# Two expert layers around an attention layer: slot chunks of 3, 4 and 3 tiles instead of 2, and constant products in TensorE's waits

**Profile.** One profiled execution on the slowest core, in us unless ns is written; L12 is line 12 of the kernel. 1 busy time (PEld: TensorE's weight loads), 2 busy tenths in 40 slices (PEclk: granted clock), 3 DMA queues, 4 the chain that ended last, 5 costly groups with the idle time before them and its releaser, 6 DMA issues.

```text
span 1096.2 us, 21094 instructions
## 1 busy us (share of the span) xinstructions
PE 1022.1 (93%) x7922; PEld 992.3 (91%) x7922; DVE 777.3 (71%) x2326; ACT 414.0 (38%) x830; POOL 649.4 (59%) x638
## 2 busy tenths in 40 slices
PE   5959999999999999599999999579999999999996
PEld 4849999999999999489999999569999999999996
DVE  7895877777777777455666655677777787787874
ACT  5623222222223222167777776422223222222221
POOL 5217777667776675344444444267766766777754
PEclk9858999999999999889999999679999999999998
DMA  8646334344343321430101111154443343432210
GB/s 269 197 140 133 110 117 113 112 108 112 112 115 111 91 78 60 132 119 25 41 33 40 40 39 40 58 114 123 120 110 98 92 130 111 117 98 76 66 56 23
DMA packets 73748, 106.40 MB, mean 97 GB/s; under 512 B 21918, under 2 KB 54690, under 8 KB 73584
## 3 DMA queue, kind: packets, MB, share of 16 engines
q0 software_dynamic: 23680, 56.62, 18.7%
q1 hardware_dynamic: 49968, 48.45, 14.7%
HBM read 81.98 MB, written 37.95 MB: 109 GB/s over the span
## 4 chain that ended last, share of the span: by engine, by line
PE 86%; DVE 7%; issue 2%; POOL 2%; ACT 1%; DMA 1%; POOLq 0%; SPq 0%; DVEq 0%
PE bank L589 41%; PE bank L602 20%; PE bank L682 8%; PE bank L695 7%; PE bank L571 3%; PE bank L534 2%; PE bank L555 1%; PE bank L525 1%; POOL slots L399 1%; PE bank L667 1%; DVE idx L952 1%; DVE stats L933 1%; PE bank L704 1%; DVE slots L976 0%; POOL slots L383 0%
## 5 line engine op out<-in xcount | busy, mean ns | idle before, releaser
L589 PE MATMUL bank<-xT,w_hl 128*128 128x256 f32 x3840 | 521.9, 286 | 2.9 <-DVE xT L1055 2.9
L589 PEld LDWEIGHTS bank<-xT,w_hl 128*128 128x128 f32 x3840 | 485.5, 193 | 3.7 <-DVE xT L1055 3.7
L821 ACT ACTIVATE act<-bank 128x256 f32<-128x256 f32 x320 | 122.6, 383 | 523.3 <-PE bank L589 523.3
L602 PE MATMUL bank<-w_hl,m_ring 128*128 128x256 f32 x1920 | 282.9, 283 | 0.9 <-DVE m_ring L1110 0.9
L602 PEld LDWEIGHTS bank<-w_hl,m_ring 128*128 128x128 f32 x1920 | 253.1, 192 | 2.0 <-DVE m_ring L1110 1.7
L1106 DVE TENSOR_TENSOR act<-act,bank 128x256 f32<-128x256 f32 x320 | 133.6, 418 | 138.7 <-ACT act L821 136.3
L391 POOL DMA_INDIRECT slots<-normed_tokens,rows_in x144 | 146.4, 1016 | 45.2 <-issue 37.3
L1110 DVE TENSOR_TENSOR m_ring<-act,m_ring 128x256 fp32r<-128x256 f32 x320 | 136.6, 427 | 10.9
L501 POOL TENSOR_TENSOR sqsum<-sqsum,sq 128x512 f32<-128x512 f32 x56 | 74.3, 1326 | 107.7 <-ACT sq L893 107.5
L416 POOL DMA_INDIRECT token_sums<-slots,rows_out x80 | 88.4, 1105 | 48.3 <-DVE slots L1127 24.9
L1108 DVE CAST m_ring<-act 128x256 fp32r<-128x256 f32 x320 | 108.2, 338 | 11.0
(11 more groups left out here) (134 smaller groups left out, 966.1 us busy)
## 6 DMA issues: line engine op xcount, KB each, us to landing
normed_tokens<-xn SPq DMA_DIRECT2D x16, 516.0 KB, 3.8
w_raw<-in_L_ffn_W_in SPq DMA_DIRECT2D x32, 256.0 KB, 3.2
w_raw<-in_L_ffn_W_in SPq DMA_DIRECT2D x16, 384.0 KB, 3.3
w_raw<-in_L_ffn_W_out SPq DMA_DIRECT2D x16, 384.0 KB, 3.2
x<-in_L_attn_inputs SPq DMA_DIRECT2D x8, 512.0 KB, 7.9
out_x<-x SPq DMA_DIRECT2D x8, 512.0 KB, 2.9
x<-token_sums SPq DMA_DIRECT2D x7, 512.0 KB, 7.2
slots<-normed_tokens,rows_in POOLq DMA_INDIRECT x160, 3.5
```

Source lines behind the costliest of these rows:

```text
L589: mm = nc.tensor.matmul(bank[s % 4][:, half * SW:(half + 1) * SW], w_in_hl[:, (q // CPE) % 2, a, kt, f0:f0 + P], xT[:, q % 2, c, kt, 0:SW] ...
L602: mm = nc.tensor.matmul(bank[4 + q % 2][:, sl * D:(sl + 1) * D], m_ring[:, s % 4, a, sl * P:(sl + 1) * P], w_out_hl[:, q // CPE, c, ft, :] ...
L821: nc.scalar.activation(m_act[:, s % 4, :], bank[s % 4][:, 0:SW], ACT.Gelu).then_inc(gelu_done, 1)
```

**Timings so far.**

- median of three runs: 1097.53 us (1097.5 to 1098.16)
- profiled execution: 1098.02 us, span 1096.2 us
- busy: TensorE, VectorE, GpSimd, ScalarE: 1022.1, 777.3, 649.4, 414.0 us
- matmul lines: L589 first product, L602 second, L682 scores, L695 values: 521.9, 282.9, 104.0, 101.5 us
- chain that ended last: PE 86%, DVE 7%, issue 2%, POOL 2%

**Task.**

```python
x = x + 0.5 * moe(layernorm(x))        # 8 experts, 2 of them per token
x = x + attention(layernorm(x))        # 1024 fixed keys and values
x = x + 0.5 * moe(layernorm(x))        # the same weights again

def moe(xf):
    probs = softmax(xf @ Wg)                       # (4096, 8)
    top_vals, top_idx = top_k(probs, 2)
    # every expert takes its first C = 1280 (token, choice) pairs, first choices first
    keep = position_in_expert < C
    gates = top_vals * keep; gates /= max(gates.sum(-1), 1e-9)
    a, g = split(slots @ W_in[e], 2)               # 256 -> 2 x 512
    out = (gelu(a) * g) @ W_out[e]                 # 512 -> 256
    return sum over both choices of gate * out

def attention(h):
    g = gelu(h @ keys.T)                           # (4096, 1024)
    return (g / norm(g) * sqrt(1024)) @ values
```

**Modification.**

- An expert's ten tiles are worked in three chunks of 3, 4 and 3 tiles. A first product is 12 matmuls of 384 or 512 columns, a second one 9 or 12 of 256.
- Each half of a first product has a bank of its own (two steps go round four banks); the transposes of a chunk fill banks 6 and 7. The second products of every chunk use banks 4 and 5, two tiles in each, so a chunk waits for the adds of the chunk before. Part of the transposed slots and of the hidden ring lies in the space of val.
- A chunk's slots are gathered into the buffer of the chunk three before it, once that one's gates are picked; two chunks (before: four) are loaded ahead. GpSimd stores a chunk's sums and then loads those of the next.
- The values are loaded and split after layer 0 and not during it; the weights of layer 1 wait for that.
- keep_busy: matmuls of constants into unused banks, in TensorE's order outside the expert layers.

```diff
-SW = 256
-IN_BUFS = 5
+TILES = (3, 4, 3)
+OFF = (0, 3, 7)
+AHEAD = 2
-CPE = CAP // SW
+CPE = len(TILES)
+SPLIT_STEPS = {2: 0, 4: 1, 6: 2, 8: 3}
+FILLED = {0: 4, 1: 4, 5: 4, 6: 6, 7: 12}
...
 def pair(i, last):                       # GpSimd
     for q in range(PAIR):
         b, j = divmod(q, CPE)
-        if not (last and q + 4 >= PAIR):
-            load_slots(i, q + 4)
-        if j == 0:
-            all_stored_before(i, q)
-            load_sums(i, q)
-        if j < CPE - 1:
-            if j:
-                rows_free(i, q + 1)
-            load_sums(i, q + 1)
-        pool.wait_ge(result_added, i * PAIR + (layer * LAYER_CHUNKS + q + 3))
+        chunk = i * PAIR + (layer * LAYER_CHUNKS + q)
+        if not (last and q + CPE >= PAIR):
+            pool.wait_ge(gate_picked, chunk + 1)
+            load_slots(i, q + CPE)
+        pool.wait_ge(result_added, chunk + 3)
         store_sums(i, q)
+        if not (last and q + 1 == PAIR):
+            n, p = (i, q + 1) if q + 1 < PAIR else (i + 1, 0)
+            if p % CPE == 0:
+                all_stored_before(n, p)
+            else:
+                rows_free(n, p)
+            load_sums(n, p)
...
+def keep_busy(n, dst):                   # TensorE
+    for _ in range(n):
+        nc.tensor.matmul(dst[:], before[:], iota_lo[:, 0, :, :].rearrange("p n t -> p (n t)"), start=True, stop=True)
...
 def front(i, s, last=False):             # TensorE
...
-        for half in range(2):
+        if done >= 2:
+            pe.wait_ge(hid_done, done - 1)
+        for half, ready in enumerate((first_half, first_done)):
...
-                    mm = nc.tensor.matmul(bank[s % 4][:, half * SW:(half + 1) * SW],
-                                          w_in_hl[...], xT[:, q % 2, c, kt, 0:SW],
+                    mm = nc.tensor.matmul(bank[2 * (s % 2) + half][:, 0:width(q)],
+                                          w_in_hl[...], xT_of(q, c)[:, kt, 0:width(q)],
...
 def back(i, s):                          # TensorE
     pe.wait_ge(hid_ready, i * STEPS + (layer * LAYER_STEPS + s + 1))
-    if ft == 0:
-        pe.wait_ge(result_added, i * PAIR + (layer * LAYER_CHUNKS + q + 1))
-    for sl in range(SL):
+    for sl in range(TILES[q % CPE]):
+        if ft == 0 and sl == 0 and chunk:
+            pe.wait_ge(pair_added, chunk)
+        if ft == 0 and sl == 2 and chunk:
+            pe.wait_ge(result_added, chunk + 2)
...
 pe.wait_ge(keyT_ready, 2 * KT)
+keep_busy(14, bank[0])
 experts(0)
...
-lna_transposes(0, 0, (xT_ready, LAYER_CHUNKS))
+pe.wait_ge(xT_ready, KT * LAYER_CHUNKS)
+keep_busy(48, RT)
+lna_transposes(0, 0, None)
...
 def back(i, s):                          # VectorE
-    for q in range(PAIR):
-        if s == q * FT + (FT + 1 if q % CPE == 0 else FT - 1):
-            add_result(i, q)
+    q, ft = divmod(s, FT)
+    if ft == FT - 1:
+        add_result(i, q)
```

More of the change, by code:

```diff
@@ L97, in macaron_kernel @@
         sqsum = sb("sqsum", [P, 2, CW])
-        slots = sb("slots", [P, IN_BUFS * SL * DR + 2 * SL * D])
+        slots = sb("slots", [P, ST_E * DR + 2 * MAX_SL * D])
         pcol = sb("pcol", [P, 1])
@@ L143, in macaron_kernel @@
         bank = [ctx.enter_context(nc.psum_tensor(f"bank{i}", [P, 512], F32)) for i in range(8)]
-        rows = slots[:, 0:IN_BUFS * SL * DR].rearrange("p (a d) -> p a d", d=DR)
-        io = slots[:, IN_BUFS * SL * DR:].rearrange("p (a d) -> p a d", d=D)
+        rows = slots[:, 0:ST_E * DR].rearrange("p (a d) -> p a d", d=DR)
+        io = slots[:, ST_E * DR:].rearrange("p (a d) -> p a d", d=D)
         marks_b = slots[:].bitcast(BF16)[:, 0:MARKS * MARK_COLS].rearrange("p (m n) -> p m n", m=MARKS)
@@ L161, in macaron_kernel @@
         keep = sq[:, 1, 3 * ST_ALL + 3 * T:3 * ST_ALL + 5 * T].rearrange("p (k t) -> p k t", k=K)
-        slot_in = [rows[:, SL * b:SL * (b + 1), :] for b in range(IN_BUFS)]
-        sum_rows = [io[:, SL * b:SL * (b + 1), :] for b in range(2)]
-        val_raw = (act[:, 2:ACTS, :].rearrange("p a (s d) -> p (a s) d", d=D), sqsum[:].rearrange("p a (s d) -> p (a s) d", d=D))
+        slot_in = [rows[:, OFF[j]:OFF[j] + TILES[j], :] for j in range(CPE)]
+        sum_rows = [io[:, MAX_SL * b:MAX_SL * (b + 1), :] for b in range(2)]
+        val_raw = w_raw[:, 0:ST * D].rearrange("p (s d) -> p s d", s=ST)
         w_flat = w_hl[:].rearrange("p b h n -> p (b h n)")
@@ L172, in macaron_kernel, with xT_of, m_of, width @@
         TP, RT = bank[6], bank[7]
+        val_flat = val[:].rearrange("p h s d -> p (h s d)")
+        def xT_of(q, h):
+            if q % 2 == 0:
+                return xT[:, h, :, :]
+            return val_flat[:, h * KT * CW:(h + 1) * KT * CW].rearrange("p (k n) -> p k n", k=KT)
+        def m_of(s, h):
+            return m_ring[:, s % 3, h, :] if s % 3 < 2 else val_flat[:, (2 * KT + h) * CW:(2 * KT + h + 1) * CW]
+        def width(q):
+            return TILES[q % CPE] * P
+        def rows_before(q):
+            return 16 * sum(TILES[p % CPE] for p in range(q % 2, q, 2))
         x_loaded = [sem(f"x_loaded{c}") for c in range(CH)]
@@ L189, in macaron_kernel @@
         gate_masked, gate_picked = sem("gate_masked"), sem("gate_picked")
-        gate_loaded = [sem(f"gate_loaded{q}") for q in range(4)]
+        gate_loaded = [sem(f"gate_loaded{q}") for q in range(AHEAD)]
         x_back = [sem(f"x_back{c}") for c in range(CH)]
@@ L199, in macaron_kernel @@
         w_hi, w_split = sem("w_hi"), sem("w_split")
-        slot_loaded = [sem(f"slot_loaded{b}") for b in range(IN_BUFS)]
+        slot_loaded = [sem(f"slot_loaded{j}") for j in range(CPE)]
         slot_stored = [sem(f"slot_stored{b}") for b in range(2)]
@@ L287, in add_gates @@
                     sp.wait_ge(xn_stored[b], 16 * (CH // XN + (layer * CH // 2 if b >= 2 else 0)))
-                for q in range(4):
-                    sp.wait_ge(slot_loaded[q], 32 * (layer * 2 * NPAIR + 1))
+                for q in range(AHEAD):
+                    sp.wait_ge(slot_loaded[q], 16 * TILES[q] * (layer * 2 * NPAIR + 1))
                 sp.dma_start(gates_v, half_gate[:]).then_inc(gates_added, 16)
@@ L293, in _ @@
                 store_xn(r)
-                if r == 6:
-                    for h in range(2):
-                        sp.dma_start(val_raw[h], val_v[:, h * (ST // 2):(h + 1) * (ST // 2), :]).then_inc(val_loaded, 16)
                 if r == 3:
@@ L379, in load_first @@
                 def load_first(q):
-                    for s in range(SL):
-                        n = q * SL + s
+                    for s in range(TILES[q]):
+                        n = OFF[q] + s
                         nc.gpsimd.indirect_dma_start(
@@ L387, in load_slots @@
                 def load_slots(i, q):
-                    for s in range(SL):
-                        col = (2 * i + q // CPE) * ST_E + q % CPE * SL + s
+                    for s in range(TILES[q % CPE]):
+                        col = (2 * i + q // CPE) * ST_E + OFF[q % CPE] + s
                         nc.gpsimd.indirect_dma_start(
-                            out=slot_in[q % IN_BUFS][:, s, :], out_offset=None, in_=xnorm,
-                            in_offset=bass.IndirectOffsetOnAxis(ap=rows_in[:, col:col + 1], axis=0)).then_inc(slot_loaded[q % IN_BUFS], 16)
+                            out=slot_in[q % CPE][:, s, :], out_offset=None, in_=xnorm,
+                            in_offset=bass.IndirectOffsetOnAxis(ap=rows_in[:, col:col + 1], axis=0)).then_inc(slot_loaded[q % CPE], 16)
                 def load_gates(q):
-                    for s in range(SL):
-                        n = q % CPE * SL + s
+                    for s in range(TILES[q]):
+                        n = OFF[q] + s
                         nc.gpsimd.indirect_dma_start(
@@ L453, in experts @@
                 pool.wait_ge(gates_stored, 16 * (layer + 1))
-                for q in range(4):
-                    pool.wait_ge(slot_loaded[q], 32 * (layer * 2 * NPAIR + 1))
+                for q in range(AHEAD):
+                    pool.wait_ge(slot_loaded[q], 16 * TILES[q] * (layer * 2 * NPAIR + 1))
                     load_gates(q)
-                pool.wait_ge(gates_added, 16 * (layer + 1))
                 if layer == 1:
                     pool.wait_ge(sums_stored, 16 * CH)
+                all_stored_before(0, 0)
+                load_sums(0, 0)
+                pool.wait_ge(gates_added, 16 * (layer + 1))
+                load_slots(0, 2)
                 for i in range(NPAIR - 1):
@@ L565, in slot_transposes @@
                     chunk = i * PAIR + (layer * LAYER_CHUNKS + q)
-                    pe.wait_ge(slot_loaded[q % IN_BUFS], i * (32 * PAIR // IN_BUFS) + 32 * (layer * LAYER_CHUNKS // IN_BUFS + q // IN_BUFS + 1))
-                    if not isinstance(chunk, int) or chunk:
-                        pe.wait_ge(xT_ready, chunk)
+                    j = q % CPE
+                    pe.wait_ge(slot_loaded[j], 16 * TILES[j] * (i * 2 + layer * 2 * NPAIR + q // CPE + 1))
+                    if chunk:
```

(122 more changed lines are left out.)

54 lines of the change are left out of this document (33 added, 21 removed).

**Forecast.** TensorE was taken to bound the expert layers, chains through other engines at half clock the stretch between. Terms -12 - 7 + 2 + 10 = -7 us gave 1090.5 us, range 1066 to 1114.

**After the run.** The kernel now needs 3.4% more time.

The changed kernel takes 1133.8 us (1130.71 to 1138.92, four runs) against 1097.51 us in the same session: a ratio of 1.0337, interval 1.0309 to 1.0365. It became 36 us slower, where 7 us faster was forecast.

What follows compares the result with a forecast made beforehand.

Steps and rivals of the forecast that it cites:

- Wider products save 12 us: First products in the expert layers: one set of 384, 512 and 384 columns costs 584 ns instead of 600, 768 times.
- Of an expert's three boundaries between chunks one waits 0.6 us for the adds, 10 us in all, the other two come out even: Before a chunk's second products: VectorE needs 3.8 us against TensorE's 3.2 us of work; 0.6 us wait, 16 times, adds 10 us.
- Both layers wait for three gathers in place of two, 2 us: Start of both expert layers: first transposes wait for three gathers instead of two, adding 2 us together.
- The rival: sums loaded after the store hold up every boundary, 1118 us: GpSimd's late sums cost 0.8 us at 48 boundaries, 38 us instead of 10, giving 1118 us; chance of slower 0.33.
- Constant products warm the clock and give 7 us: Starts of both expert layers and attention: constant matmuls recover work lost to the slow clock, 8 us at most, 7 taken.

**Why the prediction was wrong.**

The main cause: the change brought three orders of work that make engines wait, and they cost 43 us together. With all three mended, and nothing else, the kernel took 1090.44 us in place of 1133.8, 0.8% under the 1098.9 us of the kernel before. Each was also mended alone: the slots of a layer's third chunk gathered before the gates, 1122.24 us; a chunk's sums loaded before the chunk before is stored, 1121.72 us; VectorE's adds ahead of the low parts of the slots after next, 1117.34 us.

Point by point:

- *Wider products save 12 us.* Right in kind, and too small. Products of 384 and 512 columns start 174 and 229 ns apart, so a set (two of 384 columns and one of 512) takes 2 x 174 + 229 = 577 ns in place of 600, and 768 sets save 18 us. The Trainium skill (TensorE: Matmul & The Clock Gate, section "Back-to-back issue gap") states N / 2.4 + 2.5 ns at full clock for an isolated product of N columns, by estimate 162.5 and 216 ns; the rows here, of products in a stream, are above both, and the measurement decides.
- *Of an expert's three boundaries between chunks one waits 0.6 us for the adds, 10 us in all, the other two come out even.* The wait at the one boundary was there and mis-sized: 0.62 us stands in the trace, and with VectorE's adds made first the distance between the transposes around it shrank by 0.87 us. The other two did not come out even: their distances shrank by 0.29 and by up to 0.31 us. That makes 1.2 to 1.5 us an expert, 19 to 23 us for 16, and the kernel with the adds made first took 16.5 us less. This alone ate the 18 us that the products saved: an expert took 45.57 us after the change and 45.35 before.
- *Both layers wait for three gathers in place of two, 2 us.* This held for the first chunk: from the first gather to the first product 7.78 and 8.04 us in place of 6.86 and 6.83. What was missed is the third chunk. Two chunks were loaded ahead in place of four, the third queued on GpSimd behind seven gathers of gates and three of sums, and TensorE stood 6.31 us in the one layer and 6.45 in the other; behind the first of these waits its clock was 0.50. The sum had no term for it; with three chunks gathered ahead the kernel took 11.6 us less.
- *The rival: sums loaded after the store hold up every boundary, 1118 us.* The wait was right and its place wrong. Inside a layer the load is in time: with the sums loaded before the store, layer 0 took 374.39 us in place of 374.55. At the end of a layer there is no next chunk to hide it, and the last adds waited 6.35 and 6.37 us. The prediction's own sum had no term for the ends; with the sums loaded before the store the kernel took 12.1 us less.
- *Constant products warm the clock and give 7 us.* This failed in its mechanism. The constants end too early: in front of attention 9.84 us before TensorE's next work, in front of the layers 4.45 and 3.45 us before it. In all three places the first products behind the wait ran at a granted clock of 0.50 (92.06 to 96, 489.46 to 492 and 744 to 748 us), the lower of the two levels. A layer's first twelve products of 384 columns took 4.00 us, as they did without any constants (4.01 and 3.89 us), against 2.09 at full clock. With the three orders mended the kernel takes 1090.44 us with the constants and 1088.74 us without any. What they give in the routing of layer 1 (1.2 us between the first scores and the first gather) they lose in front of layer 0, whose first product came at 89.12 us with them and at 87.13 without. Nor was the 8.53 us of attention's first 24 products before the change a fixed price of a cold clock: they took 7.44 us in the run without constants, and 7.11 to 8.39 us in six profiled executions with them. No run shows what constants would give that last to the end of a wait.

The kernel with the three orders mended took 1090.44 us, next to the forecast of 1090.5 us for the change. That is chance: in it the products save 18 us in place of 12, and the constants give nothing in place of 7.

What stays open is the first 92 us: the profiled execution after the change began its gathers 6 us later than before. Without the constants in the routing they began at 78.7 us, but the median did not move (1134.08 us), and with them the start varied from 78.3 to 87.1 us between the profiled executions of five kernels.

**What to carry to other kernels.**

When chunks get wider and fewer are kept ahead, write down for the first, the second, the third and the last chunk of a loop what its engine queue holds in front of each gather; the steady state hides what the ends pay twice. Where two chunks come to share a buffer, put the work that frees it first in the order of the engine that frees it: here that was worth about as much as the wider products.

Read the price of a cold clock from several profiles with the gap left alone, before filling it: one slow start in one profile was no measure of what filling gives. After filling it, look at the granted clock of the first real products behind the gap: here it was 0.50 with the filling as without.

**What was not expected of the hardware.**

The granted clock fell in a wait of 6.3 us inside a layer, and the twelve products after it took 4.51 us in place of 2.75. It fell as well in the 4.82 us between the last constant product and the transposes of attention: 1.00 up to 459 us, 0.50 from 463.4 us.

The same first 24 products of attention took 7.44 us after 14.78 us of idle TensorE in one kernel, and 8.53 us after 13.11 us in another. From 4 to 6 us after the first of them the granted clock was 1.00 in the former and 0.50 in the latter. So in two kernels with the same products behind an unfilled gap the slow start differed by over a microsecond.
